# The step-input product of a selective scan, made by GpSimd instead of VectorE

## What was changed

The product of every group (`POOL_INPUTS` holds all four groups of a tile) is issued by GpSimd in a new function `scan_inputs`, with the same operands and shape; VectorE's `inputs` returns at once. GpSimd waits for the step inputs (a new semaphore `m_dtx`) and for the buffer to come free, and signals `m_u_pool`, which the scan now waits for. VectorE also waits for it before it overwrites `m_dtx`. GpSimd works through its items in order, so the split of later weight units comes after the products of the scan items ahead of it. To free semaphores, three loads at the start now share one semaphore, and their users wait for all three.

```diff
@@ -63,6 +63,7 @@
 SEG = HL + 1
 G_RING, DA_RING = 3, 3
 FF_GROUPS = 6
+POOL_INPUTS = (0, 1, 2, 3)
 G_KEEP = G_REP + 2
 
 
@@ -207,6 +208,12 @@
     return ((2 * b + half) * DT + i) * (N_ST // NG) + g
 
 
+def inputs_made(n, on_pool):
+
+    per = N_ST // NG
+    return n // per * sum((g in POOL_INPUTS) == on_pool for g in range(per)) + sum((g in POOL_INPUTS) == on_pool for g in range(n % per))
+
+
 def decays_made(n):
 
     per = DT * N_ST // NG
@@ -231,7 +238,7 @@
 SMALL, SMALL_W = columns([("b_gate", FK), ("b_up", FK), ("conv_w", DT * K_CONV), ("conv_b", DT), ("b_dt", DT), ("D", DT),
                           ("A_log", DT * N_ST), ("W_x", DT * 64), ("W_dt", D_IN), ("route_A", HC * (E * R_LORA + E)), ("Bw", H)])
 
-SEMS = """const_in rope_in small_in bdown_in x_in_0 x_in_1 x_in_2 x_in_3 x_other x_out unit_in_0 unit_in_1 unit_in_2 unit_in_3
+SEMS = """const_in rope_in small_in x_in_0 x_in_1 x_in_2 x_in_3 x_out unit_in_0 unit_in_1 unit_in_2 unit_in_3
 unit_hi unit_split unit_used
 half_out_0 half_out_1 half_in_0 half_in_1 half_in_2 half_in_3 consts_ready eps_set negA_exp dve_step act_step x_added
 ln_stat ln_sqrt ln_rows ln_turned ln_hi ln_lo
@@ -239,7 +246,7 @@
 a_scores a_max a_max_split a_max_turned a_max_rows a_max_in_0 a_max_in_1 a_ones_in a_scores_T a_exp a_values a_quad_kept a_quad_turned a_normed o_turned o_hi o_lo a_out
 f_gate f_up f_tanh f_gated f_mul f_split f_acc
 m_proj m_pad_zero m_pad m_conv m_silu m_ssm m_ssm_kept m_rms_in m_rms_sqrt m_rows m_turned m_rows_kept m_bc_out m_bc_in_0 m_bc_in_1
-m_dt_pre m_dt_exp m_dt_ln m_dt_clip m_dt_sub m_dt m_last_kept m_st_zero m_dA m_u m_h m_diag m_hT m_hT_kept m_y m_y_kept
+m_dt_pre m_dt_exp m_dt_ln m_dt_clip m_dt_sub m_dt m_last_kept m_st_zero m_dA m_dtx m_u m_u_pool m_h m_diag m_hT m_hT_kept m_y m_y_kept
 g_v g_v_kept g_k g_q g_swap g_cos g_rot g_roped g_q_high g_k_split g_q_split g_scores g_shift g_exp g_inv g_p g_turned g_pT_act g_pT_dve
 g_values g_hi g_lo g_out
 l_h l_read l_wh l_turned l_kept l_out
@@ -588,9 +595,9 @@
                     load_quad(b, j)
 
             load_units(RING_IN)
-            sp.dma_start(x[:, 1], x_d[1].rearrange("(t p) h -> p t h", p=P)).then_inc(s["x_other"], 16)
+            sp.dma_start(x[:, 1], x_d[1].rearrange("(t p) h -> p t h", p=P)).then_inc(s["small_in"], 16)
             sp.dma_start(small[:, 0:SMALL["Bw"][0]], small_d[:, 0:SMALL["Bw"][0]]).then_inc(s["small_in"], 16)
-            sp.dma_start(bdown[:, :], bdown_d.partition_broadcast(P)).then_inc(s["bdown_in"], 16)
+            sp.dma_start(bdown[:, :], bdown_d.partition_broadcast(P)).then_inc(s["small_in"], 16)
             for n, it in enumerate(items):
                 nxt = first_unit[n] + len(item_units(it))
                 b = it[1]
@@ -626,7 +633,10 @@
 
                     load_units(first_unit[n] + RING_IN)
 
-                    sp.wait_ge(s["m_u"], (2 * b + 1) * DT * N_ST // NG - it[4])
+                    read = (2 * b + 1) * DT * N_ST // NG - it[4]
+                    for sem, on_pool in ((s["m_u"], False), (s["m_u_pool"], True)):
+                        if inputs_made(read, on_pool):
+                            sp.wait_ge(sem, inputs_made(read, on_pool))
                     load_bc(b, 1, 0 if it[4] else 1)
                     load_units(nxt)
                 elif it == ("gqa", 0):
@@ -669,7 +679,24 @@
                     c["did"](nc.gpsimd.tensor_scalar(w_hi[:, r], w, 1.0, 1.0, ALU.mult, ALU.mult), s["unit_hi"])
                     c["did"](nc.gpsimd.tensor_tensor(w_lo[:, r], w, w_hi[:, r].bitcast(F32), ALU.subtract), s["unit_split"])
 
+            def scan_inputs(b, half, i, g):
+
+                n = scan_group(b, half, i, g)
+                slot = n % G_RING * NG
+                if g not in POOL_INPUTS:
+                    return
+                pool.wait_ge(s["m_dtx"], n // (2 * N_ST // NG) + 1)
+                if n >= G_RING:
+                    pool.wait_ge(s["m_hT"], 2 * (n - G_RING + 1))
+                    pool.wait_ge(s["m_last_kept"], lasts_kept(n - G_RING))
+                if i == 0:
+                    pool.wait_ge(bc_in[g * NG // QS], 16 * 2 * (2 * b + half + 1))
+                c["go"](nc.gpsimd.tensor_tensor(m_st[:, slot:slot + NG, 1:SEG], m_dtx[:, i % 2].unsqueeze(1).broadcast_to([P, NG, HL]),
+                                                m_bc[:, g * NG:(g + 1) * NG], ALU.mult), s["m_u_pool"])
+
             for n, it in enumerate(items):
+                if it[0] == "scan":
+                    scan_inputs(*it[1:])
                 if it[0] == "topk":
 
                     split_units(kd_first)
@@ -939,7 +966,7 @@
             def ssm_part(b, i):
                 if i == 0:
                     if b == 0:
-                        pe.wait_ge(s["small_in"], 16)
+                        pe.wait_ge(s["small_in"], 48)
                     claim(6, s["m_ssm_kept"])
                 need(s["m_silu"])
                 for t in range(TT):
@@ -1285,7 +1312,7 @@
 
             def attn_heads(b):
                 if b == 0:
-                    act.wait_ge(s["small_in"], 16)
+                    act.wait_ge(s["small_in"], 48)
                     go(A(negA[:, :], col("A_log"), ACT.Exp), s["negA_exp"])
 
                 for k in range(A_LAG, A_STEPS + A_LAG + 3):
@@ -1614,7 +1641,7 @@
                 first = done["rows"] == 0
                 done["rows"] += 1
                 if done["rows"] == 2:
-                    dve.wait_ge(s["x_other"], 16)
+                    dve.wait_ge(s["small_in"], 48)
                 own(s["x_added"], 0)
                 for t in range(TT):
                     if first:
@@ -1666,8 +1693,7 @@
                 go(V.memset(a_quad, 1.0), s["a_ones"])
                 if b == 0:
                     dve.wait_ge(s["const_in"], 16)
-                    dve.wait_ge(s["small_in"], 16)
-                    dve.wait_ge(s["bdown_in"], 16)
+                    dve.wait_ge(s["small_in"], 48)
                 for m in range(HC):
                     if b == 0:
 
@@ -1794,7 +1820,7 @@
 
                 def time_inputs(i):
                     at = (half + i // DT) * HL
-                    did(V.tensor_tensor(m_dtx, m_dt[:, i % 4:i % 4 + 2], m_xs[:, i % DT:i % DT + 2, at:at + HL], ALU.mult))
+                    did(V.tensor_tensor(m_dtx, m_dt[:, i % 4:i % 4 + 2], m_xs[:, i % DT:i % DT + 2, at:at + HL], ALU.mult), s["m_dtx"])
 
                 def skip():
 
@@ -1808,6 +1834,8 @@
 
                     n = scan_group(b, half, i, g)
                     slot = n % G_RING * NG
+                    if g in POOL_INPUTS:
+                        return
                     if n >= G_RING:
                         dve.wait_ge(s["m_hT"], 2 * (n - G_RING + 1))
                         dve.wait_ge(s["m_last_kept"], lasts_kept(n - G_RING))
@@ -1826,7 +1854,14 @@
                 if (i, g) == (0, 0):
                     inputs(half, 0, 0)
                 slot, dA = n % G_RING * NG, n % DA_RING * NG
-                dve.wait_ge(s["m_u"], n + 1)
+
+                def inputs_ready():
+
+                    if g in POOL_INPUTS:
+                        dve.wait_ge(s["m_u_pool"], inputs_made(n + 1, True))
+                    else:
+                        dve.wait_ge(s["m_u"], inputs_made(n + 1, False))
+
                 if held and g == 1:
                     skip()
                 if i % 2 and (half, i) != (1, DT - 1):
@@ -1835,7 +1870,9 @@
                     elif g == 2:
                         time_steps_2(i + 1)
                     elif g == N_ST // NG - 1:
+                        inputs_ready()
                         time_inputs(i + 1)
+                inputs_ready()
                 dve.wait_ge(s["m_dA"], decays_made(n))
                 own(s["dve_step"], 0)
                 states = m_st[:, slot:slot + NG].rearrange("p a t -> p (a t)")
```

## What the kernel has to compute

```python
D_IN, N = 1024, 16
dt = jax.nn.softplus(ts @ W_dt.T + b_dt)
A = -jnp.exp(A_log.astype(jnp.float32))

def step(state, inp):
    dt_t, B_t, C_t, u_t = inp
    dA = jnp.exp(dt_t[..., None] * A)
    state = state * dA + (dt_t * u_t)[..., None] * B_t[:, None, :]
    y = jnp.einsum('bdn,bn->bd', state, C_t)
    return (state, y)
```

## Baseline

| | |
|---|---|
| time, median of 3 | 2763.69 us (2743.09 to 2764.91) |
| span of the profiled execution | 2758.0 us (its own time is not listed apart from the three) |
| mean granted TensorE clock | 0.942 |
| TensorE matmul busy | 2429.3 us (88%) |
| VectorE busy | 1974.5 us (72%) |
| ScalarE busy | 1532.5 us (56%) |
| GpSimd busy | 946.2 us (34%) |
| scans run | 128, the first starts at 572.0 us, the last at 1309.6 us |

### Profiler output for the unedited kernel

How to read it: one execution, slowest core, us unless ns; L and a number is a source line. 1 busy time by engine, 2 the same in 40 slices (tenths; PEclk the granted TensorE clock), 3 DMA queues, 4 the chain that set the end, 5 groups by cost and what they waited for, 6 DMA issues and landing times.

```text
span 2758.0 us, 38541 instructions
## 1 busy us (share of the span) xinstructions
PE 2429.3 (88%) x13208; PEld 1899.8 (69%) x13208; DVE 1974.5 (72%) x3075; ACT 1532.5 (56%) x3267; POOL 946.2 (34%) x862
## 2 busy tenths in 40 slices
PE   6998989869897869998899799999799999988678
PEld 4345357658786758888677688877578887866556
DVE  4654743569898569999533778884778885389995
ACT  1562741378884267886111566663466665488941
POOL 3022036200013500004565556664556665531110
PEclk8797999979998979999999899999899999999888
DMA  6234228031210131211232111111111111210000
GB/s 222 52 91 122 63 93 286 23 120 50 93 62 24 54 100 57 90 56 41 62 88 84 35 43 52 53 54 58 39 38 51 54 51 47 77 39 24 12 1 31
DMA packets 104120, 185.47 MB, mean 67 GB/s; under 512 B 10648, under 2 KB 19480, under 8 KB 103800
## 3 DMA queue, kind: packets, MB, share of 16 engines
q1 hardware_dynamic: 103928, 183.01, 22.3%
HBM read 151.58 MB, written 31.00 MB: 66 GB/s over the span
## 4 chain that ended last, share of the span: by engine, by line
PE 63%; DVE 20%; ACT 8%; issue 6%; DMA 1%; POOL 1%; SPq 0%; DVEq 0%; ACTq 0%; POOLq 0%
PE ps L731 54%; PE ps L745 6%; PE ps L892 2%; DVE k_low L2031 1%; DVE m L1842 1%; DVE f_lo L1607 1%; DVE tables L2031 1%; ACT m L1416 1%; DMA stack_scratch<-a 1%; DVE m L1816 1%; ACT m L1395 1%; DVE k_rows L2038 1%; ACT a L1306 1%; DVE f_hi L1606 1%; DVE k_rows L2041 1%
## 5 line engine op out<-in xcount | busy, mean ns | idle before, releaser
L669 POOL TENSOR_SCALAR w_hi<-w_in 128x512 fp32r<-128x512 f32 x346 | 251.4, 727 | 1288.0 <-DMA w_in<-units 717.8
L670 POOL TENSOR_TENSOR w_lo<-w_in,w_hi 128x512 fp32r<-128x512 f32 x346 | 475.7, 1375 | 28.8
L731 PE MATMUL ps<-hT_hi,w_lo 128*128 128x512 f32 x864 | 364.6, 422 | 22.6 <-DVE a L1640 5.8
L731 PE MATMUL ps<-hT_hi,w_hi 128*128 128x512 f32 x864 | 346.7, 401 | 0.0
L731 PE MATMUL ps<-hT_lo,w_hi 128*128 128x512 f32 x864 | 345.4, 400 | 0.0
L1842 DVE TENSOR_TENSOR_SCAN m<-m,m 128x1028 f32<-128x1028 f32 x128 | 303.3, 2369 | 11.2 <-ACT m L1416 3.8
L731 PEld LDWEIGHTS ps<-m,tables 128*128 128x128 f32 x2048 | 249.6, 193 | 22.1 <-issue 5.8
L731 PE MATMUL ps<-m,tables 128*128 128x128 f32 x2048 | 252.7, 277 | 6.2 <-ACT tables L1385 6.2
L1416 ACT ACTIVATE m<-m_rows,negA 128x256 f32<-128x256 f32 x512 | 217.4, 502 | 3.9 <-DVE m_rows L1793 3.4
L731 PEld LDWEIGHTS ps<-hT_hi,w_lo 128*128 128x128 f32 x864 | 167.9, 194 | 60.8 <-issue 13.0
L731 PE MATMUL ps<-g,g 128*128 128x128 f32 (+3 forms) x704 | 173.2, 394 | 36.5 <-ACT g L1470 15.0
(11 more groups left out here) (266 smaller groups left out, 5361.1 us busy)
## 6 DMA issues: line engine op xcount, KB each, us to landing
w_in<-units SPq DMA_DIRECT2D x357, 256.0 KB, 2.6
w_hi<-halves_scratch SPq DMA_DIRECT2D x62, 256.0 KB, 3.6
w_lo<-halves_scratch SPq DMA_DIRECT2D x62, 256.0 KB, 4.0
stack_scratch<-a SPq DMA_DIRECT2D x48, 256.0 KB
a<-stack_scratch SPq DMA_DIRECT2D x64, 192.0 KB, 4.5
m<-bc_scratch SPq DMA_DIRECT2D x16, 512.0 KB, 5.4
halves_scratch<-w_hi SPq DMA_DIRECT2D x31, 256.0 KB, 3.3
halves_scratch<-w_lo SPq DMA_DIRECT2D x31, 256.0 KB, 3.5
```

Source lines behind the costliest of these rows:

```text
L669: c["did"](nc.gpsimd.tensor_scalar(w_hi[:, r], w, 1.0, 1.0, ALU.mult, ALU.mult), s["unit_hi"])
L670: c["did"](nc.gpsimd.tensor_tensor(w_lo[:, r], w, w_hi[:, r].bitcast(F32), ALU.subtract), s["unit_split"])
L731: ins = T.matmul(out, lhsT, rhs, start=start, stop=stop)
```

## Measured

Slower: a run takes 2.6% more time than it did.

The changed kernel takes 2829.81 us (median of 4, 2826.78 to 2840.6) against 2762.76 us for the kernel before in the same comparison: a ratio of 1.0263, 95% interval 1.0222 to 1.0303. It is slower by about 67 us. The forecast was 2900 us, 137 us slower, in a range from 2825 to 2975 us: the measured time lies within it, 5 us above its lower end.

The account below looks back on a forecast made before the run. VectorE was taken to bound the scan stages. Moved products add 95 to 160 us, say 130, over 128 groups, and later weight splits some 5 us for each stage; predicted 2900 us, range 2825 to 2975 us.

Parts of the forecast that it names:

- VectorE as the limit of the scan stage: In the scan stages VectorE sets the pace, about 4.65 us a group, and TensorE works at that pace.
- TensorE's pace: In the scan stages, if the moved product cost VectorE nothing, TensorE would set the pace at about 4.3 us a group.
- the best gain: Over 128 groups of the scan stages, at most some 0.35 us each, 45 us, if nothing came back.
- The engines taking turns: Beside the scans, one GpSimd operation of 512 elements costs VectorE 1.0 to 1.3 us, as if the two alternate.
- The price of a product: A moved product costs VectorE 2.0 to 2.5 us and saves 1.26; a group takes 5.4 to 5.9 us, not 4.65.
- Later weight splits: Weight splits for what follows a scan queue behind GpSimd's last products, costing some 5 us for each stage.
- Merged waits free: The merged waits of the loads at the kernel's start should be worth little.
- Three state buffers enough: In the scan stages, three state buffers keep the order of the work from adding much to a group.

## Looking back

### Why the forecast had the right side and too large a loss

The forecast was 2900 us, 137 us slower, in a range from 2825 to 2975 us. Measured were 2829.8 us, 67 us slower, 5 us inside the range. The side and the mechanism were right; the size was about twice too large.

**The main cause, first.** The change made the kernel 67 us slower because VectorE's scans and GpSimd's products take turns instead of running at the same time. A product that took 1.20 us on VectorE takes at least 2.34 us on GpSimd, and for 1.7 us of that, by the account below, VectorE is held off or waits longer than before. With the products cut to 8 of 256 steps and every wait left in place a scan stage took 284.6 us and the kernel 2728.9 us; with whole products on VectorE a stage took 304.7 us, with whole products on GpSimd 334.4 us. A stage has 64 groups. So per group the product costs 20.2 / 64 = 0.32 us of stage time on VectorE and 49.8 / 64 = 0.78 us on GpSimd. The difference of 0.46 us, times 128 groups, is 59 us. Another 6.7 us lie between the stages, and these two make nearly all of the 67 us.

**VectorE as the limit of the scan stage: right, with TensorE close behind.** The forecast put TensorE's pace at about 4.3 us a group and the best gain at 45 us. With the products nearly gone a group took 284.6 / 64 = 4.45 us, and the kernel gained 33 us. That TensorE then sets the pace is argued from its busy time, 268.9 of 284.8 us, and was not tested.

**The engines taking turns: right.** It was read from a few weight splits beside scans, one scan of 3.25 instead of 2.30 us. After the change the mean scan took 2.93 us, and the 79.2 us of product that left VectorE in the first stage came back whole: its busy time there went from 281.0 to 285.1 us. With products of 8 steps it was 199.0 us. The profile counts the time held off as busy time, so the busy share alone hides it.

**The price of a product: this term was mis-sized.** The forecast let a moved product cost VectorE 2.0 to 2.5 us and added the net of it, 0.75 to 1.25 us, to the whole group, for 95 to 160 us. Measured, the net was 0.46 us. The product's own time was close, 2.34 us where about 2.5 us was forecast. What failed is that nearly its whole time was charged to the group as if VectorE had no time of its own to spare. That was read from 60 us in which VectorE was busy for 98%; over the whole first stage it was 281.0 of 305.9 us, 92%. A group of it held 24.9 / 64 = 0.39 us in which VectorE was idle, and 14.7 / 64 = 0.23 us of operations that read PSUM and weren't stretched by a product (L1751 and L1805, 7.5 and 7.2 us in the first stage). Less these two, 2.34 us leaves 1.72 us.

Measured in the first stage: (285.1 - 281.0 + 79.2) / 64 = 1.30 us of stretch and (49.8 - 24.9) / 64 = 0.39 us of new idle time, 1.69 us together, against 1.24 us saved. That the hidden part lies in just those two places is an account that adds up, and was not tested on its own. Making each product twice bears out the size of the turns, since the second one cost 1.89 us. But it speaks against the account as a complete one: by it nothing was left for the second product to hide in, and it should have cost its full 2.34 us. The new idle time isn't all waiting for products either: VectorE waited 20.7 us for them in the first stage, where it had made them itself before, and its wait for TensorE before the skip connection rose from 9.0 to 19.0 us. Whether TensorE's granted clock, 0.93 instead of 0.96 there, has a part in that is not shown.

The Trainium skill, page "GPSIMD Engine Reference", section "Engine selection", puts GpSimd about two times slower than VectorE for operations with two inputs; 2.34 against 1.20 us agrees.

**Later weight splits, about 5 us a stage: the right kind of cost, about 2 us of it shown.** The stretch between the stages grew from 130.6 to 137.2 us. It was 136.9 us with the products cut to 8 steps and 131.2 us with all products back on VectorE, so it comes with the moved products but not with their length. Some 2.2 us of it are splits that now meet VectorE's work behind the stage: two of its operations took 1.69 and 1.63 us instead of 0.69 us each, and TensorE's wait behind them rose from 9.4 to 11.6 us. Behind the second stage the same wait rose from 9.4 to 11.7 us. Putting the splits back beside the last products is no remedy: it brought 2.9 us back in the stretch, each stage lost 7 us, and the kernel took 2835.0 us. Another 3.3 us is VectorE's wait for TensorE at the last skip connection of the stage, 6.9 instead of 3.6 us; it was 6.9 us with products of 8 steps too, and its cause stays open.

**Merged waits free: right. Three state buffers enough: not tested.** The merged semaphore and the new signals, with all products on VectorE, made a ratio of 1.0001. No run had a fourth buffer. VectorE waited for GpSimd's products for 38.7 us in all, while GpSimd itself waited 95.1 us for ScalarE's copies of the last states and 70.8 us for transposes, both of which free a buffer. Moving one product in four back so as to take VectorE's wait to 9.6 us still left the kernel at 2814.2 us, slower than the 2801.0 us of the same number of products with 27.1 us of the wait left. So that wait is no price beside the turns. Why these two kernels lie 13 us apart, where whole turns would give nothing, stays open.

### What to carry to other kernels

Before work goes from VectorE to GpSimd, look in the trace for a place where the two already meet: if a short GpSimd operation lasts as long as the VectorE instruction beside it, they share turns, and as an estimate from this one kernel a move pays only where GpSimd's time is shorter than VectorE's saved time plus its idle time and its PSUM reads. Here that was 2.34 us against 1.24 + 0.39 + 0.23 = 1.86 us, and the move lost 0.46 us a group. Count VectorE's idle time over the whole stage, not over its fullest stretch, before adding the price. A second product, with most of that room used up, cost four fifths of its own time. When busy time doesn't fall after work has left an engine, compare the mean duration of an unchanged instruction before looking for new waits.

### What the runs showed of the hardware

- A GpSimd operation on SBUF that starts behind a scan does nothing until the scan ends: 32 elements took 2.30 us beside a scan of 2.30 us, 0.246 us at its fastest.
- A VectorE operation with one SBUF input and a scalar, from SBUF to SBUF (L1779, 128x512 in 0.43 us), is held off as well: 1.23 us on average in the first scan stage. One with an input in PSUM (L1777) kept its 0.75 us. The Trainium skill, page "SBUF — State Buffer", section "SBUF: two separate sides", names two-port modes beside two SBUF inputs as the cases that contend, and these two numbers agree.
- Between 32 and 1024 elements the fastest GpSimd products took 0.246 and 2.339 us: 2.1 ns an element, and about 0.18 us that doesn't grow with them.
- The time for which VectorE was held off is shown as busy time of its own instructions: 281.0 us in the first scan stage with 79.2 us of products, 285.1 us without them.
